# A graph network's scatter matmuls: registers in two sets, and the attention's table stored in another order

### What is the reference?

```python
def _attention_aggregate(h_proj, sender, receiver, attn_vec, num_nodes):
    h_sender = h_proj[sender]
    h_receiver = h_proj[receiver]
    e = einsum('ehd,hd->eh', h_sender, attn_vec[:, :HD]) + einsum('ehd,hd->eh', h_receiver, attn_vec[:, HD:])
    e = leaky_relu(e, 0.2)
    alpha = exp(e - segment_max(e, receiver, num_nodes)[receiver])
    alpha = alpha / (segment_sum(alpha, receiver, num_nodes)[receiver] + 1e-8)
    return segment_sum(h_sender * alpha[..., None], receiver, num_nodes)

h_in = _attention_aggregate(h_proj, src, dst, a_in, n)
h_out = _attention_aggregate(h_proj, dst, src, a_out, n)
```

### What was edited?

TensorE's registers for the chunk offsets are allocated as two sets. The set for the next group is loaded inside the current one: in the build after the fifth of eight chunks, in the weighted sum between the eight long matmuls and the eight short ones. The last lap of each loop is written out, so that nothing is loaded past the end. In the table's store, each direction's score columns go out ahead of its features; direction 0's wait for direction 0's scores alone, GpSimd's first gather waits for direction 0's table alone, and VectorE decodes the edge order between the two directions' scores.

```diff
--- before.py
+++ after.py
@@ -536,15 +536,12 @@
         def add_to(t, where, lhsT, rhs):
             return t.matmul(where, lhsT, rhs, start=False, stop=True, skip_group_check=True)
 
-        def load_row(t, row, least, most):
-
-            regs = [t.alloc_register(f"off{j}_{nc.next_id()}") for j in range(GROUP)]
-            t.load(regs, row)
+        def register_sets(t):
+
+            return [[t.alloc_register(f"off{k}_{j}_{nc.next_id()}") for j in range(GROUP)] for k in range(2)]
+
+        def values(t, regs, least, most):
             return [t.snap(g, min_val=least, max_val=most) for g in regs]
-
-        def load_tiles(t, d, c):
-            return load_row(t, tile_off[0:1, d, c], 0, TILES - 1)
-
 
         def slot(s):
             return PS[:, s * BQ * BANK:(s + 1) * BQ * BANK].rearrange("p (b n) -> p b n", b=BQ)[:, :, 0:BW // BQ]
@@ -587,20 +584,29 @@
             t.wait_ge(sorted_ready, 1)
             for k in range(2 * BQ):
                 clear_bank(t, k)
-            with t.Fori(0, GR[1] // RING_S) as i:
+            regs = register_sets(t)
+
+            def group(i, s, following):
+                g = RING_S * i + s
+                turn = values(t, regs[s], 1, BQ * BANK * (BANDS - 1) + CELLS)
+                t.wait_ge(src_ready, g + 1)
+                for j in range(GROUP):
+                    t.wait_ge(slot_free, turn[j] & 63)
+                    t.wait_ge(dst_ready, g * GROUP + j + 1)
+                    for b in range(BQ):
+                        w = BW // BQ
+                        last = add_to(t, PS[:, bass.ds((turn[j] & (BQ * BANK)) + b * BANK, w)], oh_s[s][:, :, j],
+                                      oh_d[j % RING_D][:, b * w:(b + 1) * w])
+                    last.then_inc(chunk_done, 1)
+                    if following and j == GROUP // 2:
+                        t.load(regs[1 - s], cell_turn[:, bass.ds((g + 1) * GROUP, GROUP)])
+
+            t.load(regs[0], cell_turn[:, 0:GROUP])
+            with t.Fori(0, GR[1] // RING_S - 1) as i:
                 for s in range(RING_S):
-                    g = RING_S * i + s
-                    c = bass.ds(g * GROUP, GROUP)
-                    turn = load_row(t, cell_turn[:, c], 1, BQ * BANK * (BANDS - 1) + CELLS)
-                    t.wait_ge(src_ready, g + 1)
-                    for j in range(GROUP):
-                        t.wait_ge(slot_free, turn[j] & 63)
-                        t.wait_ge(dst_ready, g * GROUP + j + 1)
-                        for b in range(BQ):
-                            w = BW // BQ
-                            last = add_to(t, PS[:, bass.ds((turn[j] & (BQ * BANK)) + b * BANK, w)], oh_s[s][:, :, j],
-                                          oh_d[j % RING_D][:, b * w:(b + 1) * w])
-                        last.then_inc(chunk_done, 1)
+                    group(i, s, True)
+            for s in range(RING_S):
+                group(GR[1] // RING_S - 1, s, s < RING_S - 1)
 
         def build_act(a):
             a.sem_inc(slot_free, BANDS)
@@ -1289,8 +1295,8 @@
                 d, b = int(n >= GR[0]), n % RING1
                 if n == 0:
                     p.wait_ge(order0_ready, 1)
-                    for name in ("att0", "att1"):
-                        p.wait_ge(table[name], 32)
+                if n in (0, GR[0]):
+                    p.wait_ge(table[f"att{d}"], 32)
                 if n >= RING1:
                     p.wait_ge(spilled1[b], 16 * (n // RING1))
                     p.wait_ge(scores_here, n - RING1 + 1)
@@ -1308,6 +1314,8 @@
             def keep(n):
                 d, b = int(n >= GR[0]), n % RING1
                 g = (n - GB[d]) * GROUP
+                if n == 0:
+                    p.wait_ge(table["att1"], 32)
                 for q in range(FLYING):
                     p.wait_ge(landed1[b][q], 16 * PER * (n // RING1 + 1))
                 p.tensor_copy(sE[d][:, g:g + GROUP, :], ring1[:, b, :, D:]).then_inc(scores_here, 1)
@@ -1388,20 +1396,32 @@
         def weighted_pe(t, d):
 
             clear_psum(t)
-            with t.Fori(0, LP[d]) as i:
+            regs = register_sets(t)
+
+            def fetch(k, g):
+                t.load(regs[k], tile_off[0:1, d, bass.ds(g * GROUP, GROUP)])
+
+            def group(i, b, following):
+                n = GB[d] + RING2 * i + b
+                tiles = values(t, regs[b % 2], 0, TILES - 1)
+                t.wait_ge(scaled_ready, n + 2)
+                for j in range(GROUP):
+                    s = (b % 2) * GROUP + j
+                    add_to(t, PS[:, bass.ds(tiles[j] * P, P)], OH[:, s, :], ring2[:, b, j, 0:D])
+                if following:
+                    fetch(1 - b % 2, RING2 * i + b + 1)
+                t.wait_ge(oh_cast, n + 1)
+                for j in range(GROUP):
+                    at = bass.ds(tiles[j] * (SPLIT * HEADS) + DEG_COL, SPLIT * HEADS)
+                    last = add_to(t, PS[:, at], OHw[:, b % 2, j, :], exs[:, b % 2, j, :])
+                last.then_inc(weighed, 1)
+
+            fetch(0, 0)
+            with t.Fori(0, LP[d] - 1) as i:
                 for b in range(RING2):
-                    c = bass.ds((i * RING2 + b) * GROUP, GROUP)
-                    tiles = load_tiles(t, d, c)
-                    n = GB[d] + RING2 * i + b
-                    t.wait_ge(scaled_ready, n + 2)
-                    for j in range(GROUP):
-                        s = (b % 2) * GROUP + j
-                        add_to(t, PS[:, bass.ds(tiles[j] * P, P)], OH[:, s, :], ring2[:, b, j, 0:D])
-                    t.wait_ge(oh_cast, n + 1)
-                    for j in range(GROUP):
-                        at = bass.ds(tiles[j] * (SPLIT * HEADS) + DEG_COL, SPLIT * HEADS)
-                        last = add_to(t, PS[:, at], OHw[:, b % 2, j, :], exs[:, b % 2, j, :])
-                    last.then_inc(weighed, 1)
+                    group(i, b, True)
+            for b in range(RING2):
+                group(LP[d] - 1, b, b < RING2 - 1)
             t.wait_ge(weighed, RING2 + GB[d] + GR[d])
             t.drain().then_inc(weighted_done, 1)
 
@@ -1445,12 +1465,12 @@
             sp.wait_ge(scattered, 16 * EC)
             sp.wait_ge(score_summed, 1)
             sp.dma_start(back_i, order0.rearrange("(p k) o -> p (k o)", p=P)).then_inc(order0_here, 16)
-            sp.wait_ge(proj_ready, 1)
-            sp.wait_ge(parts_ready, 1)
             for d in range(2):
                 rows = T_att[d].rearrange("(t p) f -> p t f", p=P)
+                sp.wait_ge(parts_ready, d + 1)
+                sp.dma_start(rows[:, :, D:], parts[:, d, :, :]).then_inc(table[f"att{d}"], 16)
+                sp.wait_ge(proj_ready, 1)
                 sp.dma_start(rows[:, :, 0:D], h[:, :, :]).then_inc(table[f"att{d}"], 16)
-                sp.dma_start(rows[:, :, D:], parts[:, d, :, :]).then_inc(table[f"att{d}"], 16)
             spill_sp(sp)
             sp.wait_ge(x_final, 1)
             sp.dma_start(out[0:(TILES - 1) * P, :].rearrange("(t p) f -> p t f", p=P), x[:, 0:TILES - 1, :]) \
@@ -1566,17 +1586,18 @@
                     if k < SPLIT - 1:
                         dve_link(v.tensor_tensor(kept, left, part, ALU.subtract))
                         left = kept
-            v.nop().then_inc(parts_ready, 1)
-            v.wait_ge(proj_summed, 1)
-            v.tensor_copy(h[:, :, :], ps3).then_inc(proj_ready, 1)
+                v.nop().then_inc(parts_ready, 1)
+                if d == 0:
+                    v.wait_ge(order0_here, 16)
+                    k0 = idx[:, 0, 0:CH[0]]
+                    dve_link(v.tensor_scalar(k0, back_i, 255, None, ALU.bitwise_and))
+                    dve_link(v.tensor_scalar(key[:, 0, 0:CH[0]], k0, -1.0, None, ALU.add))
+                    v.tensor_scalar(k0, back_i, 8, None, ALU.arith_shift_right).then_inc(order0_ready, 1)
+                    v.wait_ge(proj_summed, 1)
+                    v.tensor_copy(h[:, :, :], ps3).then_inc(proj_ready, 1)
             v.wait_ge(self_summed, 1)
             dve_link(v.tensor_tensor(comb, ps3, row(brow[:, ROW["L3_bias"], :]), ALU.add))
             v.nop().then_inc(self_ready, 1)
-            v.wait_ge(order0_here, 16)
-            k0 = idx[:, 0, 0:CH[0]]
-            dve_link(v.tensor_scalar(k0, back_i, 255, None, ALU.bitwise_and))
-            dve_link(v.tensor_scalar(key[:, 0, 0:CH[0]], k0, -1.0, None, ALU.add))
-            v.tensor_scalar(k0, back_i, 8, None, ALU.arith_shift_right).then_inc(order0_ready, 1)
             v.tensor_copy(figures, iota[:, 0:BASE])
             for d in range(2):
                 whole = digit_i[:, 0, 0:CH[d]]
```

### What does the profiler show before the change?

The page is one execution under the profiler, slowest core; times in us unless marked ns, Lnnn a source line. Parts: engine busy times, 40 slices in busy tenths (PEclk is TensorE's granted clock), DMA queues, the critical chain, the costliest instruction groups (busy, mean ns, idle before and its releaser), DMA issues.

```text
span 3673.1 us, 46525 instructions
## 1 busy us (share of the span) xinstructions
PE 2217.1 (60%) x12603; PEld 1303.9 (35%) x12659; DVE 2275.1 (62%) x3122; ACT 834.8 (23%) x1389; POOL 1652.6 (45%) x1455
## 2 busy tenths in 40 slices
PE   0688777778968999857333333334557554336663
PEld 0333545544534555524311111112456211115563
DVE  8999888885497003532233334337577896349877
ACT  0198333320012001120000100002334221004442
POOL 7300333330477777740266666657644666630000
PEclk9799999999979999979555555555589897555797
DMA  2000111114434342044433333332367333320352
GB/s 65 0 0 0 45 45 45 45 40 135 125 108 117 87 100 42 1 96 102 67 90 89 91 93 90 90 86 74 88 206 232 101 88 96 88 48 0 107 176 85
DMA packets 195114, 301.51 MB, mean 82 GB/s; under 512 B 120540, under 2 KB 133818, under 8 KB 194922
## 3 DMA queue, kind: packets, MB, share of 16 engines
q1 hardware_dynamic: 138986, 175.88, 15.1%
q0 software_dynamic: 40512, 62.87, 9.2%
q10 hardware_dynamic: 15552, 61.94, 5.6%
HBM read 191.65 MB, written 88.01 MB: 76 GB/s over the span
## 4 chain that ended last, share of the span: by engine, by line
PE 28%; DMA 24%; issue 17%; DVE 15%; POOL 9%; ACT 5%; ACTq 0%; DVEq 0%; SPq 0%; POOLq 0%; PEldq 0%
DMA arena<-T_att,idx 23%; PE PS L537 10%; POOL arena L1304 9%; PE PS L698 6%; PE PS L883 6%; ACT arena L513 3%; DVE arena L558 3%; PE PS L972 3%; DVE arena L1195 1%; DVE arena L373 1%; PE PS L475 1%; DVE arena L489 1%; PE PS L959 1%; DMA T_att<-parts 0%; DVE arena L566 0%
## 5 line engine op out<-in xcount | busy, mean ns | idle before, releaser
L1304 POOL DMA_INDIRECT arena<-T_att,idx x864 | 843.2, 976 | 627.8 <-DMA arena<-T_att,idx 457.5
L537 PE MATMUL PS<-arena 128*128 128x400 f16 (+2 forms) x4320 | 781.0, 331 | 266.1 <-issue 106.0
L1139 DVE TENSOR_REDUCE arena<-PS 128x1024 f32 (+1 forms) x432 | 504.7, 1216 | 582.5 <-PE PS L1106 562.3
L537 PEld LDWEIGHTS PS<-arena 128*128 128x128 f16 (+2 forms) x4320 | 528.3, 158 | 509.1 <-issue 350.0
L1477 POOL DMA_INDIRECT order<-arena x400 | 513.3, 1283 | 252.4 <-issue 252.4
L1095 PE MATMUL PS<-ident_b,score_buf 128*32 128x128 bf16 x864 | 96.2, 279 | 552.9 <-ACT score_buf L1068 542.0
L1106 PE MATMUL PS<-arena,pick 128*128 128x512 bf16 x812 | 340.5, 525 | 139.7 <-DVE arena L1139 107.1
L558 DVE TENSOR_SCALAR arena<-arena 128x1600 f16<-128x1600 f16 x448 | 381.1, 896 | 59.8 <-PE PS L537 55.6
L698 PE MATMUL PS<-arena 128*128 128x512 f16 (+1 forms) x1575 | 318.7, 362 | 95.5 <-issue 82.1
L632 POOL TENSOR_TENSOR rdeg<-rdeg,arena 128x1600 f32<-128x1600 f32 x48 | 160.1, 3337 | 307.0 <-ACT arena L616 307.0
L1095 PEld LDWEIGHTS PS<-ident_b,score_buf 128*32 128x32 bf16 x864 | 71.3, 124 | 625.3 <-issue 554.7
(11 more groups left out here) (258 smaller groups left out, 2797.6 us busy)
## 6 DMA issues: line engine op xcount, KB each, us to landing
spill<-arena SPq DMA_DIRECT2D x108, 560.0 KB
arena<-spill ACTq DMA_DIRECT2D x108, 560.0 KB
arena<-A SPq DMA_DIRECT2D x50, 800.0 KB
A<-arena SPq DMA_DIRECT2D x50, 400.0 KB, 2.4
arena<-A SPq DMA_DIRECT2D x50, 400.0 KB
arena<-T_att,idx POOLq DMA_INDIRECT x864
order<-arena POOLq DMA_INDIRECT x400
T_att<-h SPq DMA_DIRECT2D x2, 1600.0 KB, 13.9
```

Of the source, the lines that this page charges most:

```text
L537: return t.matmul(where, lhsT, rhs, start=False, stop=True, skip_group_check=True)
L1139: v.tensor_reduce(cmax[d][:, u:u + 2, bass.ds(i * SLOTS + half * GROUP + q // 2 * QUAD, QUAD)], PS[:, u * BANK:(u + 2) * BANK].rearrange(" ...
L1304: p.indirect_dma_start(out=ring1[:, b, j, :], out_offset=None, in_=T_att[d][:, :], in_offset=bass.IndirectOffsetOnAxis(ap=idx[:, d, k:k + ...
```

### What were the times without the change?

| what | value |
|---|---|
| median of three | 3679.42 us |
| the profiled execution: its time, its span | 3675.2 us, 3673.1 us |
| busy: TensorE, VectorE, GpSimd, ScalarE | 60%, 62%, 45%, 23% |
| build, 404 to 848 us: busy TensorE, VectorE, GpSimd | 343.8, 387.1, 152.7 us |
| weighted sum of direction 0, 2690 to 2868 us: busy TensorE, VectorE | 124.3, 123.6 us |
| chain of work that ended last: gathers' DMA, gathers on GpSimd, matmuls of the `add_to` line | 23%, 9%, 10% |
| copy of h out of PSUM (VectorE) | 1777.79 to 1781.28 us |
| store `T_att<-h`, 1600 KB, median from issue to landing | 13.9 us |
| weighted sum, VectorE per group: one-hot, scaling; per four groups: copy | 1.23 us, 1.21 us; 0.39 us |
| build, VectorE: one column one-hot, undisturbed; source one-hot per group | 0.64 us; 0.68 us |

### What was expected?

The prediction took TensorE and VectorE to pace the build, register-load gaps to cost the weighted sum, and the table to lie wholly on the path. Build 30, table 13 and weighted sum 28 gave 71 us less: 3608 us, range 3570 to 3650.

### Faster or slower?

Run time stayed within half a per cent, down by 0.46%.

The changed kernel takes 3658.55 us, the median of ten runs (3652.72 to 3666.59), beside 3675.22 us for ten runs of the kernel before. The ratio is 0.9954, 95% interval 0.9942 to 0.9966: some 17 us less. The profiled execution has a span of 3653.1 us, against 3673.1 us. Behind the 17 us stand a build that is 8 us shorter, a first gather that starts 17 us sooner but whose followers give 7 us of it back, and a weighted sum that gained nothing.

The account below looks back on a forecast made before the run.

Parts of the forecast that it names:

- The weighted sum, 28 us: Weighted sum of direction 1: loading registers under the long matmuls cuts a group from 3.14 to about 2.75 us, saving 28 us.
- the case that the load holds the sequencer: Register load: if it holds TensorE's sequencer until done, only matmuls already queued hide it, and 25 to 40 us of gain remain.
- The build, 30 us: Build: the 1.3 us register-load gap between groups shrinks until VectorE limits, saving 30 of some 70 us, 57 at most.
- The table, 13 us: Table's store: the first gather needs direction 0 alone, starts 13 us sooner, and the chain of gathers carries that on.

### Why was the prediction wrong?

The prediction was 3608 us, 71 us less; 17 us came, and the time lay above the range. The main cause is that in the weighted sum TensorE's sequencer, and not a wait, sets the pace: its instructions add up to 3.14 us a group wherever the register load stands, so the 28 us forecast there did not come. The prediction had three terms.

**The weighted sum, 28 us: nothing.** This is the step that failed. The prediction read the 0.9 us between a group's short matmuls and the next group's long ones as a gap that a load issued under the long matmuls would fill. But the gap was no idle time of the sequencer. In both traces its instructions follow one another without a wait: 0.124 to 0.138 us for the address arithmetic and issue of most of the 16 matmuls (2.13 us for all of them), 0.78 us for the load of eight registers with its address, 0.23 us for their bounds check. That is 3.14 us a group before the change and 3.15 us after it, in another order, and the stage takes 3.23 and 3.25 us a group. The array has only 2.23 us of work in a group: queued long matmuls go on during the load, and the short ones, which used to be queued by then, are issued one by one behind it and take 1.1 us instead of 0.35 us. With the loads left out of this loop, so that every group adds to the tiles of the first, and all else kept, the stage fell from 181.8 to 146.0 us and the kernel to a ratio of 0.9883 of the one before (0.9868 to 0.9898). So the load costs what it cost; only its place changed. The Trainium skill, in TensorE: Matmul & The Clock Gate, Wait — 56ns, not 53.3ns?, names a bound of this kind: with hardware decode off the sequencer spends about 62 ns on a matmul, which becomes the bound once the array's work per matmul is shorter than that. This trace shows such a bound over a group, at 124 to 138 ns a matmul with its address taken from a register; which decoding was in use no run here shows.

The prediction did name the case that the load holds the sequencer, but gave it 25 to 40 us, taking the queued matmuls as cover. Cover helps an engine that is waited for, not a sequencer that is itself the limit.

**The build, 30 us: 7 to 8 us.** The prediction read 1.3 us between groups of the build as the register load, and counted on 30 of 70 us going away before VectorE became the limit. This term was sized far too large. VectorE does come near its limit: it is busy 429.7 of 473 us after the change (420.6 of 481 before), and its waits for TensorE fell from 55.6 to 35.4 us. Beside GpSimd's 3.3 us add one column for almost every cell takes 3.36 us instead of 0.63 us. The Trainium skill, SBUF — State Buffer, Who interferes with whom, has it that a tensor_scalar in a two-port mode and GpSimd share a port pair, and that whichever starts first blocks the other for its whole instruction. By that rule the trace agrees: with the adds cut to 16 of 1600 columns, 2 slow columns were left of 48, and the build took 425.5 us. Nor does the load's time go away: with GpSimd's adds cut, the build takes 424.1 us with one set and 425.5 us with two; the sequencer needs 0.785 us a chunk and 1.1 us a group beside it. With the register sets alone the kernel gained 7 us (ratio 0.9981, 0.9972 to 0.9990), and the build took 480.3 and 483.4 us in two traces with one set, 472.5 to 475.3 us in three with two.

What brings these 8 us is not shown. One reading is that the load no longer follows on VectorE's slow column in the groups where it used to. The other is TensorE's clock. At its lower level, 1.2 GHz, it stood for 41.0 and 47.8 us of the build in the two traces with one set, and for 10.2, 17.1 and 10.2 us in the three with two; without GpSimd's adds for 3.4 and 0 us, and there the two builds take the same time. In the 10 us before one such fall, at 662 us in the kernel before, TensorE had been busy for 6.6 us. A matmul of 400 columns starts 333 ns after the one before it at the lower level and 170 ns at the upper, 2.4 GHz, so a chunk of four takes 1.33 us there instead of the 0.785 us that the sequencer needs. Over the 31 us of difference that is, as an estimate, 12 us of TensorE's time, enough for the whole gain if half to two thirds of it lay where nothing else was the limit. No run separates the two.

**The table, 13 us: 17 us at the first gather, 10 us behind it.** The prediction expected the first gather 13 us sooner and the chain of gathers to carry that to the end. From the scores to the first gather GpSimd waits 21.9 us instead of 39.0 us. The start was forecast 4 us too late because the store of h was given 14 us, the median of two: the first of them landed within 9.3 us in the kernel before as after the change, the second, behind other stores, took 18.4 us. But the chain does not carry all of it. From the first gather to the ninth it takes 17.6 to 18.3 us in the four traces with the new order of the store and 11.1 to 11.5 us in the three with the old one, because the third gather waits about 7 us for an earlier one's data. From the scores to the ninth gather that is 40.2 us instead of 50.3 us, 10 us less, and at the end of direction 0's gathers it is still 10 us less. So the new order causes the delay; that the means is direction 1's stores, which run beside the first gathers and land at 1796.6 us, rests on their overlap in time and not on a run. The term of 13 us came near what was gained because two errors partly cancelled, the store's time and the overlooked traffic. Alone, the new order of the store gave a ratio of 0.9964 (0.9950 to 0.9978), some 13 us. The gathers of direction 1 took 786.5 to 802.0 us in the three traces with the old order and 797.8 to 801.8 us in the four with the new one, so nothing further is laid to the order there. At their places the changes add up: 8 us and 10 us less, 1 us more in the weighted sum, against 17 us measured.

The step in short: idle time of TensorE with no releaser but "issue" was priced as waiting that a better order removes, without adding up what its sequencer did in it.

### What carries over to other kernels?

Where matmuls are short and their addresses come from registers, add up the sequencer's instructions of one round before moving any of them: if the sum is the round's length, a new order gives nothing, and only fewer or cheaper instructions do. A busy share of TensorE that rises while the stage keeps its length (69.3 to 91.2 us of 100 here) is the same sign, since spread-out short matmuls count as busy. A table that a long serial chain waits for is worth cutting to what the first link needs, but what is left of it is then stored beside the first links, and the trace has to be read beyond the first one: here it started 17 us sooner, and 10 us of that were left at the ninth.

### What did the runs show of the hardware that was not expected?

A load of eight registers from SBUF takes TensorE's sequencer 592 ns in the median, and it holds the instructions behind it for that time, while matmuls already issued run on: during one load of the changed kernel, from 3472.75 to 3473.35 us, five passes of the long matmuls started.

In the exponentials TensorE stands once in each direction for 31.5 to 35.5 us in every trace here, with nothing in the profile to wait for. In the kernel before it is the longest wait of this line (view of the waits, 2520 to 2680 us; columns: total us, times, longest):

```profile
PE PS L1241 <- issue: 40.9, 7, 31.5
```

The weighted sum of direction 0 began at 2687 us in the kernel before, and at 2620 to 2629 us in the changed kernel and in those with one half of the change. The stand is not the reason, since all of them have it; between 2550 and 2600 us TensorE was busy 28.0 us in the kernel before and 43.2 us in the changed one. It moved no end, because the gathers run on to 3273 us. The causes of both stay open.
